# A decoder layer on one core: context and feed-forward matrices laid out on the host, without TensorE transposes of them

## The chip, the cores and the metric

The kernel runs on one NeuronCore of a Trainium2 chip. The metric is device time in microseconds (us) of one execution. The engines are named as the profile names them: PE is TensorE (PEld its weight loads), DVE is VectorE, ACT is ScalarE, POOL is GpSimd, SP is SyncE, whose queue issues every DMA here.

## The reference

One decoder layer in float32 over x of 16 x 256 x 512 (16 batches of 256 tokens). A gated long convolution, a second long convolution of context products (32 heads of 8 channels) and a feed-forward pair with quantised weights and activations, each followed by a layer norm. Cut to what is computed:

```python
x = layernorm(x + hyena(x, ...))                       # l = 16, b = 256, d = 512
x = layernorm(x + xattn(ctx, ctx, x, ssm_kernel, D))   # k = v = ctx, q = x
x = layernorm(x + ffn(x, w1, w2))

def xattn(k, v, q, ssm_kernel, D):          # B, 256, 512 -> B, 32 heads, 8, 512
    kv = einsum('bhil,bhjl->bijhl', k_, v_)
    out = causal_conv(kv, ssm_kernel) + kv * D
    return einsum('bijhl,bhil->bjhl', out, q_)

def ffn(x, w1, w2):                         # 512 -> 2048 -> 512
    return bitlinear(gelu(bitlinear(x, w1)), w2)

def bitlinear(x, w):
    rms = rsqrt(mean(w * w))
    w_quant = clip(round(w * rms), -1, 1) / rms
    scale = 127 / max(abs(x), axis=-1)
    return (clip(round(x * scale), -128, 127) / scale) @ w_quant.T
```

## The kernel before

The program has two blocks with a barrier between them. `hyena_block` computes the first sub-layer in two halves of the tokens; `heads_block` computes the second and third sub-layers head by head. No scheduler orders anything: each engine's instructions stand in the order in which its function is written, and semaphores alone tie the engines together.

**The end of `hyena_block`.** In the second half 16 output rows (`t` = 0 to 15, each a tile of 128 x 512) are multiplied out by PE (`out_part`), added to the residual and normalised by DVE and POOL (`res_stat`, `res_norm`), and stored to a scratch tensor. `res` has four buffers: SP loads the residual of row R+3 only when the store of row R-1 has landed, then stores row R (L287, L292). Among these rows the feed-forward matrices are made ready in eight parts of 1 MB, four of `w1` and four of `w2`: ACT scales and rounds a part (`round_part`, L757), DVE clips it (`clip_part`, L959), PE turns it in 16 transposes of 128 x 128 (`turn_part`, L608), and ACT copies the turned part out of PSUM in two pieces (`copy_part`, L768). The matrices were also read once before, for their mean square (`load_stat`). At the end SP fetches what the first heads need: context, Toeplitz tables of the convolution kernel, and x1.

**`heads_block`.** Each engine runs a function `body(n)`, in which it works on several heads at once: the convolution of head n on PE, attention output of head n-1, first feed-forward product of head n-2 (`ffn1`), second of head n-4 (`ffn2`). The context of a later head goes through five steps: SP loads it (`load_ctx`), ACT copies it with each block of 128 tokens reversed (`reverse_ctx`, L1166, 128 x 512), PE turns it into the PSUM bank `ctx_bank` in four transposes (`turn_ctx`, L1395), ACT copies it from there twice side by side into the tile `kx` (`copy_ctx`, L1171, 128 x 1024), and DVE multiplies pairs of channels, one operand from `ctx_bank`, one from `kx`, into `kv` (`far_pairs` L1183, `near_pairs` L1177). `ctx_tok`, `ctx_rev`, `kx`, the Toeplitz tables and one `kv` lie in the memory of a tile named `block_diag`, under which name the profile shows them.

DVE then adds two blocks of `kv` into `kv_sum` (`sum_blocks`, L1674; both operands and the result are in SBUF). PE convolves (L1412), DVE multiplies the results by the query into `z` (`times_q_up` L1691, `times_q_dn` L1700 and L1703), and POOL adds up four planes of `z` (`add_up`: L1830, L1832, L1835, L1839), four times a head, one for each block `tb` of 128 tokens. `z` has two buffers, so DVE's `times_q_up(n, 0)` waits for POOL's `add_up` of block 2 of the head before. POOL also works out two inverse deviations per head (`rstd_of_att` from L1846, `rstd_of_out` from L1857, which waits for DVE's `mean_of_out`, L1770). DVE's order around the change is:

```python
times_q_up(n, 0); times_q_dn(n, 0)
products_first(n + 1)        # far_pairs
products(n + 1)              # near_pairs
mean_of_out(n - 5); finish(n - 4)
attend(n - 1)                # L1715, waits for PE's turn_back, L1472
...
sum_blocks(n + 1)            # kv_sum
```

Of the kernel before, what the change touches and what calls it, by code (L numbers as in the profile page):

```python
# [52 lines left out]
def hyena_block(nc, w, early, dram):  # L53
# [24 lines left out]
    with ExitStack() as ctx:  # L78
# [130 lines left out]
        part_turned = sem("part_turned")  # L209
# [12 lines left out]
        PART_AT = {1 + i: i for i in range(2 * PARTS)}  # L222
        CTX_AT, PAIRS_AT = 11, 12
# [49 lines left out]
        with nc.Block() as block:  # L273
            @block.sync
            def _(sp):
# [50 lines left out]
                def part_source(i):  # L326
                    if i < PARTS:
                        return dram["w1"].rearrange("(q n p) d -> p q n d", p=P, q=PARTS)[:, i, :, :]
                    return dram["w2"][(i - PARTS) * P:(i - PARTS + 1) * P, :]

                def part_target(i, tile):
                    return tile.rearrange("p (n d) -> p n d", d=D) if i < PARTS else tile
# [82 lines left out]
                for hf in range(HALF):  # L415
                    if hf + 1 == HALF:
# [34 lines left out]
                    for t in range(T):  # L451
# [8 lines left out]
                        if hf + 1 == HALF and t == CTX_AT + 1:  # L460
                            sp.wait_ge(early["ctx_reversed"], 1)
                            sp.dma_start(early["ctx_tok"][:, 0, :], dram["ctx"][:, 2 * HD:3 * HD, :]).then_inc(early["ctx_loaded"][0], 16)

            @block.tensor
            def _(pe):
# [131 lines left out]
                def turn_part(i):  # L597
                    pe.wait_ge(clipped, i + 1)
                    low = view(part_raw[i].bitcast(F16), 0, (2, F))
                    for hh in range(2):  # L600
                        if i >= 2:
                            pe.wait_ge(part_done, 2 * (i - 2) + hh + 1)
                        elif hh == 0:
                            pe.wait_ge(ch_copied, 4 * HALF * DC)
                        out = turn_bank[2 * (i % 2) + hh][:, :, :].rearrange("p a b -> p (a b)").bitcast(F16)
# [3 lines left out]
                        last.then_inc(part_turned, 1)  # L609

                def turn_first_ctx():
                    pe.wait_ge(early["ctx_reversed"], 1)
                    pe.wait_ge(part_done, 2 * (2 * PARTS - 2) + 1)
                    for lb in range(LB):
                        last = nc.tensor.transpose(turn_bank[0][:, lb, :], early["ctx_rev"][:, 0, lb * P:(lb + 1) * P], w["ident"][:, :])
                    last.then_inc(early["ctx_turned"], 1)

                def convolve_first(tb):

                    if tb == 0:  # L620
                        pe.wait_ge(early["toep_loaded"][0], 32)
                        pe.wait_ge(early["kv_done"], 1)
                        pe.wait_ge(part_done, 2 * 2 * PARTS)
# [11 lines left out]
                for hf in range(HALF):  # L635
# [26 lines left out]
                    for t in range(T):  # L662
                        out_part(hf * T + t, range(DC) if t >= PARTIAL else [DC - 1])
                        if hf + 1 == HALF and t in PART_AT:
                            turn_part(PART_AT[t])
                        if hf + 1 == HALF and t == CTX_AT:
                            turn_first_ctx()
# [7 lines left out]
            def _(act):  # L675
# [83 lines left out]
                def copy_part(i):  # L759
                    for hh in range(2):  # L760
                        act.wait_ge(part_turned, 2 * i + hh + 1)
                        bank = turn_bank[2 * (i % 2) + hh][:, :, :].rearrange("p a b -> p (a b)").bitcast(F16)
                        if i < PARTS:
                            out = view(w["w1_t"], (4 * i + 2 * hh) * P, (P, 2), (F, DC), (1, P))
                        else:
                            out = view(w["w2_t"], hh * (FC // 2) * D + (i - PARTS) * P, (D, FC // 2), (1, P))
                        src = view(bank, 0, (DC * P, 2), (P, DC), (1, P)) if i < PARTS else view(bank, 0, (P, FC // 2), (1, P))
                        nc.scalar.activation(out, src, ACT.Copy, bias=-HALF_ONE).then_inc(part_done, 1)  # L768
# [31 lines left out]
                for i in range(2 * PARTS):  # L800
                    if i + 2 < 2 * PARTS:
                        round_part(i + 2)
                    copy_part(i)
                for h in range(2):
                    act.wait_ge(early["ctx_loaded"][h], 16)
                    reverse_blocks(nc, early, h).then_inc(early["ctx_reversed"], 1)
                act.wait_ge(early["ctx_turned"], 1)
                copy_twice(nc, early["kx"], turn_bank[0][:, :, :].rearrange("p a b -> p (a b)")).then_inc(early["kx_done"], 1)

            @block.vector  # L810
            def _(dve):
# [149 lines left out]
                def first_pairs():  # L961
                    dve.wait_ge(early["kx_done"], 1)
                    turned = turn_bank[0][:, :, :].rearrange("p a b -> p (a b)")
# [1001 lines left out]
```

## Time and profile before

| what | us |
|---|---|
| median of 3 timed runs | 1036.88 (1036.31 to 1039.31) |
| span of the profiled execution, from its first to its last instruction | 1030.8 |
| difference of the two, what lies around the span | 6.1 |
| `hyena_block`, from the start to the barrier | 0 to 457 |
| of it, the 16 output rows of the second half | 395 to 457 |
| `heads_block`, first heads | 457 to 539.5 |
| `heads_block`, 25 heads at an even pace of 16.95 us | 539.5 to 963.4 |
| last heads and the rest of the feed-forward work | 963.4 to 1030.8 |

An engine's busy time says how full it is, not that it sets the pace: that is read from which wait ends last. A row of the timeline gives the start, the duration, the engine, the line and the tile, and in brackets the idle time of the engine just before it with what ended it.

### The profile page before, as it was taken

To read this page: it belongs to the slowest core of one execution; us is meant where nothing else is said; L and a number is where in the kernel's file an instruction comes from. 1 tells how busy PE (TensorE), PEld (TensorE's weight loads), DVE (VectorE), ACT (ScalarE), POOL (GpSimd) and SP (SyncE) were. 2 spreads that over 40 slices of the span, in tenths; PEclk is the share of its full clock that TensorE was granted. 3 is DMA by queue.
4 is the path that set the end of the run, shared out by engine and by line. 5 is a ranking of instruction groups with operands and counts; after the bars stand their busy time and mean duration, and the time that the engine had idled before them with its cause. 6 is when DMAs were issued, how large, how long until landed. Compare 5 with 4: busy or idle time off the path is not lost.

```text
span 1030.8 us, 14820 instructions
## 1 busy us (share of the span) xinstructions
PE 977.3 (95%) x4555; PEld 582.6 (57%) x4555; DVE 813.1 (79%) x1539; ACT 617.1 (60%) x759; POOL 569.0 (55%) x890
## 2 busy tenths in 40 slices
PE   3899999999999999988999999999999999999985
PEld 2455555544455554546666666666666666666641
DVE  6977985786554656666999898989889898989872
ACT  5755544202565657413676767777777777777674
POOL 5410410132000002439989888989898989898861
PEclk9999999999999999989999999999999999999997
DMA  9323655365576679453454646464646464544333
GB/s 320 77 62 123 183 169 168 117 197 172 165 251 208 204 245 310 146 166 86 86 129 106 144 105 146 103 148 99 150 101 149 103 141 110 134 114 111 77 73 81
DMA packets 186924, 148.89 MB, mean 144 GB/s; under 512 B 100501, under 2 KB 141497, under 8 KB 184825
## 3 DMA queue, kind: packets, MB, share of 16 engines
q1 hardware_dynamic: 186872, 148.26, 53.2%
q8 instruction: 26, 0.43, 0.2%
q14 instruction: 26, 0.20, 0.1%
HBM read 93.49 MB, written 33.77 MB: 123 GB/s over the span
## 4 chain that ended last, share of the span: by engine, by line
POOL 36%; DVE 7%; issue 5%; PE 5%; ACT 1%; POOLq 1%; DMA 0%; DVEq 0%; ACTq 0%
POOL sum L1830 15%; POOL sum L1832 8%; POOL att L1839 4%; POOL sum L1835 3%; PE conv_bank L1412 3%; DVE kv L1177 2%; POOL a_rstd L1849 1%; DVE block_diag L1177 1%; POOL o_rstd L1860 1%; DVE z L1700 1%; PE hq_bank L1481 1%; PE back_bank L1500 1%; POOL a_shift L1851 1%; POOL a_rstd L1846 1%; POOL o_shift L1862 1%
## 5 line engine op out<-in xcount | busy, mean ns | idle before, releaser
L1830 POOL TENSOR_TENSOR sum<-z 128x640 f32<-128x640 f32 x128 | 204.9, 1601 | 3.1 <-DVE z L1703 3.1
L845 DVE SCALAR_TENSOR_TENSOR conv_all<-u,taps,conv_all 128x1024 f32<-128x1024 f32 x92 | 122.4, 1331 | 91.3 <-ACT conv_all L716 89.4
L1412 PE MATMUL conv_bank<-block_diag 128*128 128x288 f32 x508 | 140.0, 416 | 3.6 <-ACT conv_bank L1569 1.9
L1412 PE MATMUL conv_bank<-kv,block_diag 128*128 128x288 f32 x512 | 137.5, 407 | 2.6 <-ACT conv_bank L1569 1.5
L1481 PE MATMUL hq_bank<-x_lo,hq_t 128*128 128x512 f16 x512 | 123.2, 386 | 4.0 <-DMA hq_t<-hq_int 4.0
L1691 DVE TENSOR_TENSOR z<-conv_bank,qx 128x512 f32<-128x512 f32 x128 | 88.0, 687 | 43.4 <-POOL att L1839 29.7
L708 ACT ACTIVATE u<-slot_bank,bias,unscale 128x1024 f32<-128x1024 f32 x46 | 55.4, 1205 | 108.5 <-PE slot_bank L517 82.5
L1832 POOL TENSOR_TENSOR sum<-sum 128x320 f32<-128x320 f32 x128 | 112.4, 878 | 10.0
L1412 PEld LDWEIGHTS conv_bank<-block_diag 128*128 128x128 f32 x508 | 96.7, 196 | 31.0 <-ACT conv_bank L1569 2.4
L554 PE MATMUL slot_bank<-wout_t,y 128*128 128x512 f32 x256 | 112.8, 594 | 0.0
L1412 PEld LDWEIGHTS conv_bank<-kv,block_diag 128*128 128x128 f32 x512 | 94.1, 190 | 29.3 <-DVE z L1703 2.6
L517 PE MATMUL slot_bank<-x_lo,w_hi 128*128 128x512 f16 x384 | 91.1, 379 | 3.3 <-DVE x_lo L833 3.3
L1055 POOL TENSOR_SCALAR r_rstd<-r_meanvar 128x1 f32<-128x1 f32 x32 | 19.7, 615 | 133.3 <-DVE r_meanvar L869 133.3
L517 PE MATMUL slot_bank<-x_hi,w_hi 128*128 128x512 f16 x384 | 91.1, 379 | 1.7 <-ACT x_hi L688 0.8
L517 PE MATMUL slot_bank<-x_hi,w_lo 128*128 128x512 f16 x384 | 91.0, 379 | 0.0
L1754 DVE TENSOR_REDUCE g_max<-g 128x1 f32<-128x512 f32 x128 | 86.3, 676 | 5.2 <-ACT g L1617 5.2
L1481 PEld LDWEIGHTS hq_bank<-x_lo,hq_t 128*128 128x128 f16 x512 | 50.7, 99 | 64.6 <-DMA hq_t<-hq_int 4.5
L554 PEld LDWEIGHTS slot_bank<-wout_t,y 128*128 128x128 f32 x256 | 47.6, 190 | 54.3 <-issue 53.8
L1617 ACT ACTIVATE g<-back_bank,x_unscale 128x512 f32<-128x512 f32 x64 | 43.8, 684 | 57.6 <-PE back_bank L1500 57.6
L1578 ACT ACTIVATE hq_f<-g,h_scale 128x1024 f32<-128x1024 f32 x64 | 73.5, 1148 | 5.8 <-DVE h_scale L1749 5.8
L1839 POOL TENSOR_TENSOR att<-sum 128x128 f32<-128x128 f32 x128 | 65.2, 510 | 10.4 <-POOL sum L1835 0.8
L1700 DVE TENSOR_TENSOR z<-conv_bank,qx 128x384 f32<-128x384 f32 x128 | 69.3, 541 | 0.0
(187 smaller groups left out, 1775.8 us busy)
## 6 DMA issues: line engine op xcount, KB each, us to landing
x_quad<-in_w SPq DMA_DIRECT2D x10, 1024.0 KB, 8.0
v_scratch<-conv_all SPq DMA_DIRECT2D x16, 512.0 KB, 3.3
c_scratch<-v_tok SPq DMA_DIRECT2D x8, 1024.0 KB, 5.3
y<-c_scratch SPq DMA_DIRECT2D x8, 1024.0 KB, 4.9
res<-in_x SPq DMA_DIRECT2D x32, 256.0 KB, 3.0
x_scratch<-res SPq DMA_DIRECT2D x32, 256.0 KB, 3.2
block_diag<-in_ctx SPq DMA_DIRECT2D x32, 256.0 KB, 5.0
block_diag<-ssm_scratch SPq DMA_DIRECT2D x32, 256.0 KB, 4.0
```

The source lines that it names most:

```text
L517: last = nc.tensor.matmul(slot_bank[n % 2][:, q, :], wt[:, dc, e * P:(e + 1) * P], xt[:, dc, cols], start=(j == 0 and dc == 0), stop=(j == ...
L554: last = nc.tensor.matmul(slot_bank[R // 2 % 2][:, R % 2, :], y[:, cc, t, :], w["wout_t"][:, cc, :], start=(cc == 0), stop=(cc == DC - 1))
L845: ins = nc.vector.scalar_tensor_tensor(out=acc, in0=(u_first[kind] if n < 3 else u)[:, t0 + tap:t0 + tap + T // 2, :].rearrange("p t b -> ...
L1412: last = nc.tensor.matmul(view(conv_bank[tb % 2][:, hh, :], 0, (ROW64, T // 2), (1, PAIRS)), toep[:, head.buf, window * P:(window + 1) * P ...
L1481: last = nc.tensor.matmul(hq_bank[:, :], hq_t[:, fc, :], w["w2_t"][:, fc, :], start=(fc == 0), stop=(fc == FC - 1))
L1578: nc.scalar.activation(hq_f[:, half], g[:, half], ACT.Copy, scale=h_scale[:, 0:1], bias=LOW_HALF).then_inc(hq_rounded, 1)
L1691: nc.vector.tensor_tensor(view(z[:, b, :, :], 0, (4 * PLANE, T), (PLANE + 1, 4), (1, HD)), view(conv, 0, (ROW64, T), (HD, 4), (1, HD)), vi ...
L1700: nc.vector.tensor_tensor(view(z[:, b, :, :], DN, (4 * PLANE, T), (PLANE, 3), (1, HD)), view(conv, HD, (ROW64, T), (HD, 3), (1, HD)), view ...
L1754: nc.vector.tensor_reduce(g_max[:, k:k + 1], g[:, k * 512:(k + 1) * 512], AX_X, ALU.max, apply_absolute_value=True).then_inc(g_maxed, 1)
L1830: nc.gpsimd.tensor_tensor(sum2[:, :, :], z[:, b, :, 0:half], z[:, b, :, half:2 * half], ALU.add).then_inc(sum2_done, 1)
L1832: nc.gpsimd.tensor_tensor(sum1[:, :, :], sum2[:, :, 0:PLANE], sum2[:, :, PLANE:half], ALU.add).then_inc(sum1_done, 1)
L1839: nc.gpsimd.tensor_tensor(att[:, head.buf, tb, :].rearrange("p (t j) -> p t j", j=HD), sum1[:, :, DN:PLANE], sum1[:, :, 0:HD], ALU.add).th ...
```

## The change

The host hands over the context already reversed, turned and doubled (`ctx_turned`, 512 KB for a head in place of 256 KB), and both feed-forward matrices transposed. In `heads_block` SP loads a head's context straight into `kx`, which has two buffers now, and ACT copies one of the two copies into `ctx_bank`, so that DVE's products read the same two places as before; `turn_ctx`, `reverse_ctx` and `copy_ctx` are gone. At the end of `hyena_block` a clipped part is narrowed by ACT from SBUF to SBUF in one instruction of 128 x 2048 (`narrow_part`), and `turn_part` and `copy_part` are gone. The first head's products move from row 12 to row 9. The parts of `w1` are now rows of 8 KB for each partition and those of `w2` four runs of 2 KB; before it was the other way round.

```diff
-        PART_AT = {1 + i: i for i in range(2 * PARTS)}
-        CTX_AT, PAIRS_AT = 11, 12
+        PAIRS_AT = 9
...
                 def part_source(i):
                     if i < PARTS:
-                        return dram["w1"].rearrange("(q n p) d -> p q n d", p=P, q=PARTS)[:, i, :, :]
-                    return dram["w2"][(i - PARTS) * P:(i - PARTS + 1) * P, :]
+                        return dram["w1_t"][i * P:(i + 1) * P, :]
+                    return dram["w2_t"].rearrange("(q n p) e -> p q n e", p=P, q=PARTS)[:, i - PARTS, :, :]
...
-                            sp.dma_start(early["ctx_tok"][:, h, :], dram["ctx"][:, heads, :]).then_inc(early["ctx_loaded"][h], 16)
+                            sp.dma_start(early["kx"][:, h, :], dram["ctx_turned"][h]).then_inc(early["kx_loaded"][h], 16)
...
-                        if hf + 1 == HALF and t == CTX_AT + 1:
-                            sp.wait_ge(early["ctx_reversed"], 1)
-                            sp.dma_start(early["ctx_tok"][:, 0, :], dram["ctx"][:, 2 * HD:3 * HD, :]).then_inc(early["ctx_loaded"][0], 16)
+                        if hf + 1 == HALF and t == PAIRS_AT + 1:
+                            sp.wait_ge(early["kv_done"], 1)
+                            sp.dma_start(early["kx"][:, 0, :], dram["ctx_turned"][2]).then_inc(early["kx_loaded"][0], 16)
...
-                        for j in range(FC // 2):
-                            fc = hh * FC // 2 + j
-                            last = nc.tensor.transpose(out[:, j * P:(j + 1) * P], low[:, fc * P:(fc + 1) * P], w["ident16"][:, :])
...
+                def narrow_part(i):
+                    act.wait_ge(clipped, i + 1)
+                    if i == 0:
+                        act.wait_ge(slot_full, HALF * NSLOT)
+                    out = (x_hi, x_lo)[i // PARTS][:, i % PARTS, :]
+                    nc.scalar.activation(out, view(part_raw[i].bitcast(F16), 0, (2, F)), ACT.Copy, bias=-HALF_ONE).then_inc(part_done, 1)
...
-def reverse_blocks(nc, early, buf):
...
+def copy_ctx_once(nc, bank, kx):
+
+    return nc.scalar.copy(view(bank, 0, (HD, LB * T), (1, HD)), view(kx, 0, (2 * HD, LB * T), (1, HD)))
...
+                def load_kx(head):
+                    sp.wait_ge(kv_done, head.back(2).count(1, 1))
+                    sp.dma_start(kx[:, head.buf, :], dram["ctx_turned"][head.c]).then_inc(kx_loaded[head.buf], 16)
...
-                    if n.back(-2).exists():
-                        turn_ctx(n.back(-2))
...
-                    copy_twice(nc, kx, ctx_bank[:, :]).then_inc(kx_done, 1)
+                def bank_ctx(head):
+                    act.wait_ge(kx_loaded[head.buf], head.loads())
+                    act.wait_ge(kv_done, head.back(1).count(1, 1))
+                    copy_ctx_once(nc, ctx_bank[:, :], kx[:, head.buf, :]).then_inc(ctx_banked, 1)
```

On PE, from the end of one `body` to the second piece of the next, `heads_block` had these rows (`back_bank<-ident` turns x1, `ctx_bank<-ident` the context, `hq_bank` is `ffn2`):

```order
L1412 MATMUL conv_bank<-block_diag 128x8x36 x6
L1407 MATMUL back_bank<-ident,block_diag 128x128 x4
L1395 MATMUL ctx_bank<-ident,block_diag 128x128 x4
L1412 MATMUL conv_bank<-kv,block_diag 128x8x36 x2
L1481 MATMUL hq_bank<-x_lo,hq_t 128x512 x8
```

In the changed kernel the same place reads so:

```order
L1368 MATMUL conv_bank<-block_diag 128x8x36 x6
L1363 MATMUL back_bank<-ident,block_diag 128x128 x4
L1368 MATMUL conv_bank<-kv,block_diag 128x8x36 x2
L1437 MATMUL hq_bank<-x_lo,hq_t 128x512 x8
L1368 MATMUL conv_bank<-kv_sum,block_diag 128x8x36 x2
```

Four transposes a head are gone, and nothing else on PE has another place. On SP, from one head's transpose of the quantised activations (`xq_t`) to the transposes of the next stage (`hq_t`), the loads stood so before:

```order
L1354 DMA_TRANSPOSE xq_t<-xq_int 128x4x128
L1320 DMA block_diag<-x_scratch 128x1x512
L1320 DMA x_res<-x_scratch 128x1x512
L1335 DMA block_diag<-ssm_scratch 128x512
L1336 DMA block_diag<-ssm_scratch 128x2x128
L1320 DMA block_diag<-in_ctx 128x1x512
L1358 DMA_TRANSPOSE hq_t<-hq_int 128x8x128 x2
```

And now:

```order
L1321 DMA_TRANSPOSE xq_t<-xq_int 128x4x128
L1292 DMA block_diag<-in_ctx_turned 128x1024
L1288 DMA block_diag<-x_scratch 128x1x512
L1288 DMA x_res<-x_scratch 128x1x512
L1302 DMA block_diag<-ssm_scratch 128x512
L1303 DMA block_diag<-ssm_scratch 128x2x128
L1325 DMA_TRANSPOSE hq_t<-hq_int 128x8x128 x2
```

The context load is twice as large and stands first of the five. On ACT, at the end of `hyena_block`, two parts and the first head's context took these rows before (L757 rounds a part, L768 copies a turned one):

```order
L757 ACTIVATE u<-u,rms 128x2048
L768 ACTIVATE x_lo<-conv_bank 128x8x128 x2
L757 ACTIVATE conv_all<-conv_all,rms 128x2048
L768 ACTIVATE x_lo<-conv_bank 128x8x128 x6
L1166 COPY block_diag<-block_diag 128x512 x2
L1171 COPY block_diag<-conv_bank 128x1024
```

Now the first context copy stands after the third part, and the rows are these (L730 rounds, L737 narrows, L1135 fills the bank):

```order
L737 ACTIVATE x_hi<-conv_all 128x2048
L1135 COPY conv_bank<-block_diag 128x512
L730 ACTIVATE w_lo<-w_lo,rms 128x2048
L737 ACTIVATE x_hi<-conv_all 128x2048
L730 ACTIVATE u<-u,rms 128x2048
L737 ACTIVATE x_lo<-w_hi 128x2048
```

The first head's copy moved from behind the eighth part to behind the third.

## Rows read from the trace of the kernel before

**Rows 1.** The page: the chain that ended last, shares by engine.

```profile
POOL 36%; DVE 7%; issue 5%; PE 5%; ACT 1%; POOLq 1%; DMA 0%; DVEq 0%; ACTq 0%
```

**Rows 2.** 25 heads: length; busy PE, PEld, DVE, ACT, POOL; clock; DMA share; GB/s.

```profile
539.51:963.36 423.85, 423.85 (x2001) 279.34 (x2001) 382.68 (x826) 309.69 (x400) 375.66 (x600) 1.00 0.53 122
```

**Rows 3.** Timeline of PE between two heads.

```profile
803.87 0.60 PE L1395 MATMUL ctx_bank<-ident,block_diag 128*128 128x128 f32 x4
804.31 1.14 PE L1412 MATMUL conv_bank<-kv,block_diag 128*128 128x288 f32 x4
```

**Rows 4.** Waits in the 25 heads: us in total, times, longest.

```profile
DVE z L1691 <- POOL att L1839: 25.8, 25, 1.3
...
POOL o_rstd L1857 <- DVE o_mv L1770: 20.8, 25, 1.3
...
DVE x L1715 <- PE back_bank L1472: 2.5, 7, 0.5
```

**Rows 5.** Timeline of POOL over three heads.

```profile
802.37 1.00 POOL L1839 TENSOR_TENSOR att<-sum 128x128 f32<-128x128 f32 x1
...
806.28 0.46 POOL L1839 TENSOR_TENSOR att<-sum 128x128 f32<-128x128 f32 x1
...
810.90 0.19 POOL L1857 TENSOR_TENSOR o_rstd<-o_mv,eps_col 128x1 f32<-128x1 f32 x1 [0.80 <-DVE o_mv L1770]
...
827.91 0.19 POOL L1857 TENSOR_TENSOR o_rstd<-o_mv,eps_col 128x1 f32<-128x1 f32 x1 [0.82 <-DVE o_mv L1770]
...
844.81 0.19 POOL L1857 TENSOR_TENSOR o_rstd<-o_mv,eps_col 128x1 f32<-128x1 f32 x1 [0.82 <-DVE o_mv L1770]
```

**Rows 6.** Timeline of DVE over the same heads.

```profile
802.30 0.75 DVE L1674 TENSOR_TENSOR kv_sum<-kv 128x576 f32<-128x576 f32 x1
...
806.77 0.69 DVE L1691 TENSOR_TENSOR z<-conv_bank,qx 128x512 f32<-128x512 f32 x1 [1.12 <-POOL att L1839]
...
810.57 0.17 DVE L1770 BATCH_NORM_AGGREGATE o_mv<-o_stats 128x2 f32<-128x6 f32 x1
...
812.45 0.69 DVE L1715 TENSOR_TENSOR x<-back_bank,x_res 128x512 f32<-128x512 f32 x1 [0.34 <-PE back_bank L1472]
...
829.13 0.69 DVE L1715 TENSOR_TENSOR x<-back_bank,x_res 128x512 f32<-128x512 f32 x1
```

**Rows 7.** Waits in the first heads, 487 to 539.6 us.

```profile
POOL a_rstd L1846 <- DVE a_mv L1720: 1.7, 2, 1.5
POOL o_rstd L1857 <- DVE o_mv L1770: 1.3, 1, 1.3
POOL sum L1830 <- DVE z L1703: 1.1, 3, 0.5
...
DVE x L1715 <- PE back_bank L1472: 0.9, 2, 0.5
```

**Rows 8.** ACT's groups by line from 500 to 1030 us.

```profile
L1171 ACT COPY block_diag<-ctx_bank 128x1024 f32<-128x1024 f32 x28 | 28.5, 1017 | 0.0
...
L1166 ACT COPY block_diag<-block_diag 128x512 f32<-128x512 f32 x26 | 15.9, 611 | 0.0
```

**Rows 9.** All engines and the DMA from 392 to 409.6 us, columns as in group 2.

```profile
392.00:409.60 17.60, 17.24 (x96) 9.24 (x95) 11.79 (x19) 11.74 (x10) 4.96 (x6) 1.00 1.04 358
```

**Rows 10.** Timeline of SP's queue at the first output rows.

```profile
400.18 0.32 SPq L292 DMA_DIRECT2D x_scratch<-res  x1
...
409.65 0.33 SPq L287 DMA_DIRECT2D res<-in_x  x1
```

**Rows 11.** Timeline of DVE, fourth output row.

```profile
409.09 0.69 DVE L865 TENSOR_TENSOR res<-slot_bank,res 128x512 f32<-128x512 f32 x1 [4.69 <-DMA res<-in_x]
```

**Rows 12.** DMA issues of the whole run: KB each, median us to landing.

```profile
block_diag<-in_ctx SPq DMA_DIRECT2D x32, 256.0 KB, 5.0
...
conv_all<-in_w SPq DMA_DIRECT2D x3, 1024.0 KB, 9.0
...
w_hi<-in_w SPq DMA_DIRECT2D x1, 1024.0 KB, 6.9
```

More of the change, by code:

```diff
@@ L757, in round_part, with bank_first_ctx @@
                     nc.scalar.activation(part_raw[i], part_raw[i], ACT.Copy, scale=rms[:, m:m + 1], bias=LOW_HALF).then_inc(rounded, 1)
[L759 to L768, printed above, removed]
+                def narrow_part(i):
[4 more added lines that the diff above has]
+                    nc.scalar.activation(out, view(part_raw[i].bitcast(F16), 0, (2, F)), ACT.Copy, bias=-HALF_ONE).then_inc(part_done, 1)
+                def bank_first_ctx():
+                    act.wait_ge(early["kx_loaded"][0], 16)
+                    act.wait_ge(ch_copied, 4 * HALF * DC)
+                    copy_ctx_once(nc, turn_bank[0][:, :, :].rearrange("p a b -> p (a b)"), early["kx"][:, 0, :])\
+                        .then_inc(early["ctx_banked"], 1)
                 norm_first(0)
@@ L802, in _ @@
                         round_part(i + 2)
[L803 to L808, printed above, removed]
+                    narrow_part(i)
+                    if i == 2:
+                        bank_first_ctx()
             @block.vector
@@ L1320, in load @@
                     return lambda: sp.dma_start(tile[:, head.buf, :], src).then_inc(loaded[head.buf], 16)
-                def load_ctx(head):
-                    start = load("ctx", ctx_tok, head, ctx_loaded)
-                    sp.wait_ge(ctx_reversed, head.back(2).count(1, 1))
-                    start()
+                def load_kx(head):
+                    sp.wait_ge(kv_done, head.back(2).count(1, 1))
+                    sp.dma_start(kx[:, head.buf, :], dram["ctx_turned"][head.c]).then_inc(kx_loaded[head.buf], 16)
                 def load_x1(head):
@@ L1362, in body @@
                     h1, h3 = n.back(1), n.back(3)
-                    if n.c == 0:
-                        load_ctx(n.back(-3))
+                    if n.c >= 1 and n.back(-2).exists():
+                        load_kx(n.back(-2))
                     if n.back(-2).exists():
@@ L1388, in _ @@
             def _(pe):
-                def turn_ctx(head):
-                    pe.wait_ge(ctx_reversed, head.count(1, 1))
-                    if head.c >= 1:
-                        pe.wait_ge(kv_done, head.back(1).count(1, 1))
-                    for lb in range(LB):
-                        last = nc.tensor.transpose(ctx_bank[:, lb * P:(lb + 1) * P], ctx_rev[:, head.buf, lb * P:(lb + 1) * P], w["ident"][:, :])
-                    last.then_inc(ctx_turned, 1)
                 def turn_x1(head):
@@ L1955 @@
         dram[short] = nc.dram_tensor(f"in_{short}", a.shape, _mybir.dt.from_np(a.dtype), kind="ExternalInput").ap()
+    for short, a in laid_out(inputs, _np).items():
+        arrays[f"in_{short}"] = a
+        dram[short] = nc.dram_tensor(f"in_{short}", a.shape, _mybir.dt.from_np(a.dtype), kind="ExternalInput").ap()
     dram["out"] = nc.dram_tensor("out_0", (T, B, D), F32, kind="ExternalOutput").ap()
```

91 lines of the change are left out of this document (29 added, 62 removed).

## The prediction

> **What bounds the kernel now.** I read the chain of work that ended last first: POOL holds 36% of the span in it and PE 5% [rows 1]. That does not fit the second view, the busy time over 25 heads at an even pace: there PE is busy for all of its 423.85 us, which is 16.95 us a head, at the full granted clock (1.00, the 2.4 GHz level), and POOL for 375.66 [rows 2]. So two engines claim the pace, and the change takes work from only one of them. The third view, the waits of the same stretch, decides. POOL waits for one thing that counts, DVE's `o_mv`, 20.8 us in 25 heads or 0.83 a head. DVE waits 25.8 us, 1.03 a head, for POOL's `att`, and only 2.5 us, 0.10 a head, for PE [rows 4].
>
> These waits close into a ring without PE in it. In the timeline POOL ends an `att` at 806.28 + 0.46 = 806.74 [rows 5]; DVE's next `z` starts at 806.77 because of it, and the pieces that follow on DVE (`z`, both products) end with `o_mv` at 810.57 + 0.17 = 810.74 [rows 6]; POOL resumes at 810.90 with `o_rstd` [rows 5], and after its `add_up` calls the ring starts again. POOL's wait of 0.83 us lies inside the ring: DVE's leg of about 4.1 us is longer than what POOL can do meanwhile. The rest of a head, 16.95 - 0.83 = 16.12 us, is POOL's own work and its stalls. The stall is seen in the same rows: the `att` at 802.37 took 1.00 us, the next one 0.46, and DVE's `kv_sum` ran from 802.30 to 803.05 over the long one [rows 5, 6]. That is 0.54 us.
>
> PE reaches this ring only through `x<-back_bank`, where some heads wait 0.34 us (812.45) and others not at all (829.13) [rows 6]. The ring took 827.91 - 810.90 = 17.01 us with that wait in it and 844.81 - 827.91 = 16.90 us without [rows 5].
>
> The Trainium skill bears on the stall ("SBUF — State Buffer", section "Who interferes with whom"): a VectorE instruction with two SBUF inputs contends with a GpSimd instruction that reads SBUF, and the second to start is blocked. The trace agrees: `kv_sum` adds two SBUF blocks, and 0.46 us became 1.00. By the rule the stall stays, since `kv_sum` does; the sum below rests on the rows alone.
>
> **The change, part by part.**
>
> *Four transposes a head off PE.* From the first of them to the next instruction PE takes 804.31 - 803.87 = 0.44 us [rows 3]. That is PE's saving, 11 us over 25 heads, if PE alone set the pace. Since the ring runs in 16.90 us when PE keeps out of it, I take 16.95 - 16.90 = 0.05 us a head, 25 x 0.05 = 1.3 us. Bounds: nothing, because the ring's heads range up to 17.01, and 0.10 a head (all that DVE waits for PE [rows 4]), 2.5 us. PE's 0.4 us turn into waits of PE for `z`.
>
> The Trainium skill gives a figure for such transposes ("TensorE: Matmul & The Clock Gate", section "Part 4: PE-mode transpose"): about 275 ns each in a kernel. Four in a row would then cost an estimated 1.1 us a head. The starts in the rows show 0.44, as the transposes overlap; by the page's figure PE would save 27 us over 25 heads, by the rows 11, and by the ring 1.3.
>
> *ACT, per head.* The reversing copy (0.61 us) and the doubling copy (1.02) go [rows 8]; a copy of 128 x 512 from SBUF to PSUM comes. The trace has no copy of that kind: between the 0.61 of a 128 x 512 copy and the 1.02 of 128 x 1024 I take 0.61, the nearest in size. ACT is busy 309.69 of 423.85 us [rows 2] and ends no wait of the ring, so this is worth nothing either way; what covers it is 4.6 us of ACT's idle time a head. The new copy stands where the reversing copy stood, a head ahead of its products. It waits for the load and for the products before it. Were either late, `round_xq`, `pack_xq` and `copy_x1` queue behind it on ACT, and PE's `ffn1` and DVE's `z` wait for those.
>
> *SP and the DMA queue, per head.* The context load doubles to 512 KB and passes x1, the residual and two Toeplitz loads. It waits for products that ran a step earlier, so SP should not stop there. The DMA share is 0.53 [rows 2], and 256 KB more a head of 16.95 us are 15 GB/s on 122. The old load took 5.0 us to land [rows 12]; the new one is wanted most of a head later. Taken as nothing; if all 256 KB delayed the ring they would cost 262 KB / 358 GB/s [rows 9] = 0.7 us a head.
>
> *First heads, 457 to 539.5 us.* Two ACT copies and 0.44 us of PE leave each head. POOL's idle time there beyond the ring's own 0.83 is 1.7 + (1.3 - 0.83) + 1.1 = 3.3 us, which is the most that can come back; DVE's own waits for PE are 0.9 us [rows 7]. DVE feeds POOL and has little other idle time, so I take the nearer row, 0.8 us. Bounds 0 and 3.3.
>
> *End of the first block.* 128 half-precision transposes leave PE and ACT's 16 copies become 8. The price of an ACT instruction of 128 x 2048 with a stride is not shown, but ACT does not pace the rows: DVE's fourth row waited 4.69 us for its residual [rows 11], and SP could load the next one at 409.65 only, 9.5 us after it had issued the store at 400.18 [rows 10]. In between the DMA engines are full: share 1.04 and 358 GB/s from 392 to 409.6 us [rows 9]. Every later row hangs on SP's store and load one after the other, so what lands later at 409.6 shifts the block's end. The change adds 2 x 256 KB ahead of that store: 524 KB / 358 GB/s = 1.5 us. The three pieces of `w2` ahead of it come as 2 KB runs now. Before, pieces in 8 KB runs landed after 6.9 us in one case, and in mixed runs after 9.0 [rows 12], under different loads; the bytes are the same. I take 0.4 us, between 0 and 1 for all three, as the queue was full either way. Together +1.9 us, bounds 0 (if the transfers catch up before the store) and 2.5. The third context load, also doubled, is issued two rows earlier and lands within a row's time; the first products at row 9 take the place of idle DVE time, as they did at row 12. If ACT's bank copy came late there, DVE would stop at row 9 and hold the rows behind it; on ACT it stands behind the third part, well ahead of that row.
>
> **Sum.** Against the profiled span of 1030.8 us: -1.3 (ring) - 0.8 (first heads) + 1.9 (end of the first block) = -0.2, a span of 1030.6. The timed median lies 6.1 us above the span (1036.88), so 1036.7 us. By the bounds the forecast's own range is 1036.88 - 2.5 - 3.3 + 0 = 1031.1 to 1036.88 + 2.5 = 1039.4; the corner at the bottom needs three terms at their ends, and I put the case itself at 1034.0 to 1039.0.
>
> **The rivals.**
>
> *PE sets the pace.* For it: PE has no idle time in 25 heads [rows 2]. Against it: the ring, and DVE's 0.10 us of waiting for PE a head. If POOL and DVE were only keeping step, each head would run in 16.95 - 0.44 = 16.51 us, and 25 heads and about three before them would give 28 x 0.44 = 12.3 us: 1036.88 - 12.3 + 1.9 = 1026.5. It is decided by whether POOL's 16.12 + 0.83 us can shrink with PE; I see nothing in it that PE could give back beyond 0.1. Chance 0.08.
>
> *Slower, by the DMA queue at 392 to 409.6 us.* The store issued at 400.18 lands later by more than the bytes say, because the context and the short runs share the full queue with the Toeplitz loads and the last piece of `w2` comes right behind. If the rate fell to half of 358 GB/s for the added 524 KB, these cost 2.9 us and the short runs 1: +3.9, with nothing back in the heads 1040.8. It decides the sign from a slip of 3.1 us plus whatever the heads give back. Against it: the queue moved 358 GB/s in that very stretch. Chance 0.10.
>
> *Quicker first heads and no slip.* If all of POOL's 3.3 us in the first heads come back, and the doubled loads are worked off before the store matters, the sum is -1.3 - 3.3 + 0 = -4.6: 1032.3. For it: ACT's doubling copy lies in front of `seed`, for which PE waits in those heads. Against it: DVE's waits for PE are 0.9 us in all [rows 7]. Chance 0.12.
>
> **How the numbers follow.** The forecast has 0.70. About 0.3% (3.1 us) is what a measurement of this kernel can tell from no change: 1033.8 to 1040.0. Faster comes from the first rival (0.08), most of the third (0.09) and the lower edge of the forecast (0.02); slower from most of the second (0.08) and the upper edge of the forecast (0.01); the rest, 0.72, is the same. The range from 1033.0 to 1039.5 leaves out the first rival (0.08), the upper part of the second (0.06) and the lower part of the third (0.05).
>
> **What would show it.** PE gets waits for DVE's `z` (in the group of `conv_bank` from block 3 of a head) of some 0.3 to 0.4 us a head, where it had none; the distance between two `o_rstd` is 16.90, and the wait before it stays 0.8; one POOL instruction a head is still half a microsecond long under `kv_sum`; SP's load after the first row's store comes at about 411.5 in place of 409.65, and the barrier at about 459. The forecast is wrong if that distance falls well below 16.85 (then PE was the pace), if SP waits for `kv_done` or ACT for the context load in the heads, or if `kv_sum` moves so that POOL's large addition starts first and DVE is the one held up, which would make a head longer.

## The result and the profile after

| | changed | before, timed beside it | ratio (95% interval) |
|---|---|---|---|
| first timing, medians of 16 and 16 runs | 1031.58 us | 1036.76 us | 0.9958 (0.9942 to 0.9974) |
| a second timing of the same two kernels | 1031.30 us | 1034.51 us | 0.9973 (0.9958 to 0.9988) |

The change makes the kernel faster by some 3 to 4 us. The forecast, 1036.7 with a range from 1033.0 to 1039.5, was too high. The profiled execution has a span of 1025.3 us, 5.5 below that of before.

In the 25 even heads (columns as in [rows 2]) the length is 421.27 in place of 423.85 us, 16.85 a head in place of 16.95:

```profile
537.94:959.21 421.27, 419.43 (x1905) 267.22 (x1904) 377.91 (x826) 288.56 (x376) 372.82 (x600) 1.00 0.56 139
```

PE is no longer busy for the whole stretch: 419.43 of 421.27. In [rows 2] it was, to the hundredth. That equality is the first sign of what follows. Alone it would not do, because PE's busy time can stretch: `both_moves` below does the same work of PE in 412.86 us.

PE between two heads, as in [rows 3], turns x1 and goes straight on to the convolution:

```profile
698.57 0.60 PE L1363 MATMUL back_bank<-ident,block_diag 128*128 128x128 f32 x4
699.00 1.14 PE L1368 MATMUL conv_bank<-kv,block_diag 128*128 128x288 f32 x4
```

The waits of the 25 heads, as in [rows 4] (us in total, times, longest):

```profile
DVE z L1635 <- POOL att L1783: 32.4, 25, 1.4
...
POOL o_rstd L1801 <- DVE o_mv L1714: 21.0, 25, 1.3
PEld conv_bank L1368 <- DVE z L1647: 13.3, 24, 0.7
```

POOL's wait is what it was, 0.83 us a head in the even ones. DVE's wait for `back_bank` (2.5 us in [rows 4]) is gone, and PE's weight load has got a longer one for DVE's `z`, 13.3 / 25 = 0.53 us a head.

The timeline of POOL, as in [rows 5], and then that of DVE, as in [rows 6]:

```profile
537.94 0.19 POOL L1801 TENSOR_TENSOR o_rstd<-o_mv,eps_col 128x1 f32<-128x1 f32 x1 [1.27 <-DVE o_mv L1714]
...
706.31 0.19 POOL L1801 TENSOR_TENSOR o_rstd<-o_mv,eps_col 128x1 f32<-128x1 f32 x1 [0.83 <-DVE o_mv L1714]
...
714.71 0.92 POOL L1783 TENSOR_TENSOR att<-sum 128x128 f32<-128x128 f32 x1
...
723.17 0.19 POOL L1801 TENSOR_TENSOR o_rstd<-o_mv,eps_col 128x1 f32<-128x1 f32 x1 [0.83 <-DVE o_mv L1714]
...
959.21 0.19 POOL L1801 TENSOR_TENSOR o_rstd<-o_mv,eps_col 128x1 f32<-128x1 f32 x1 [0.83 <-DVE o_mv L1714]
```

```profile
707.51 0.68 DVE L1659 TENSOR_TENSOR x<-back_bank,x_res 128x512 f32<-128x512 f32 x1
...
714.57 0.75 DVE L1618 TENSOR_TENSOR kv_sum<-block_diag 128x576 f32<-128x576 f32 x1
```

The `att` under `kv_sum` takes 0.92 us here, 0.84 to 0.92 over the 25 heads, and `x<-back_bank` starts without a wait. Before the change the stall did not always fall on `att`: in 12 of the 25 heads `kv_sum` came so late that POOL's next large addition ran into it and took 2.1 us in place of 1.55. The fences show one such head of the kernel before (DVE, then POOL), and POOL's two groups in the 25 heads, before and after:

```profile
819.52 0.95 DVE L1674 TENSOR_TENSOR kv_sum<-block_diag 128x576 f32<-128x576 f32 x1
```

```profile
819.81 2.06 POOL L1830 TENSOR_TENSOR sum<-z 128x640 f32<-128x640 f32 x1
```

```profile
L1830 POOL TENSOR_TENSOR sum<-z 128x640 f32<-128x640 f32 x100 | 161.2, 1612 | 0.0
...
L1839 POOL TENSOR_TENSOR att<-sum 128x128 f32<-128x128 f32 x100 | 52.0, 520 | 8.2 <-POOL sum L1835 0.8
```

```profile
L1774 POOL TENSOR_TENSOR sum<-z 128x640 f32<-128x640 f32 x100 | 154.6, 1546 | 0.0
...
L1783 POOL TENSOR_TENSOR att<-sum 128x128 f32<-128x128 f32 x100 | 56.1, 561 | 8.2 <-POOL sum L1779 0.8
```

Together they are 213.2 us before and 210.7 after. These 2.5 us are nearly all of the 2.6 that the 25 heads gained, though the change gives POOL the same instructions.

On ACT the one copy that replaces those of [rows 8] takes 0.59 us:

```profile
L1135 ACT COPY ctx_bank<-block_diag 128x512 f32<-128x512 f32 x27 | 16.0, 593 | 0.0
```

At the first output rows the DMA engines are as full as in [rows 9], the fourth row waits 0.5 us longer than in [rows 11], and SP's load behind the first store, at 409.65 in [rows 10], comes at 410.15. The fences show the window, SP's queue and DVE:

```profile
392.00:409.60 17.60, 17.33 (x41) 7.41 (x39) 11.30 (x19) 14.93 (x9) 4.95 (x6) 1.00 1.04 357
```

```profile
400.36 0.43 SPq L290 DMA_DIRECT2D x_scratch<-res  x1
...
410.15 0.33 SPq L285 DMA_DIRECT2D res<-in_x  x1
```

```profile
409.58 0.69 DVE L837 TENSOR_TENSOR res<-slot_bank,res 128x512 f32<-128x512 f32 x1 [5.23 <-DMA res<-in_x]
```

The barrier is where it was, 457.15 (first instruction of POOL behind it) against 457.23. The first `o_rstd` comes 1.5 us sooner after it, and what follows the 25 heads is 1.4 us shorter up to the last `o_rstd`. One part of the latter is seen in the last product of `hq_bank`, here before and after (columns as in [rows 2]):

```profile
1017.10:1023.70 6.60, 6.51 (x16) 2.19 (x16) 0.00 (x0) 0.81 (x1) 0.93 (x4) 0.55 0.52 119
```

```profile
1012.80:1018.20 5.40, 5.32 (x16) 1.73 (x16) 0.00 (x0) 0.81 (x1) 0.91 (x4) 0.68 0.63 146
```

The same 16 matmuls take 6.51 us at a mean granted clock of 0.55 and 5.32 at 0.68. The change does not touch them. Both times PE had waited 4.0 us for a DMA just before.

### The profile page after: what moved, and what is told of

It reads as the page before. It is cut to its first block, busy times and chain, and to the rows that moved or that the text cites. A ratio compares the mean times of both kernels' runs of the same rounds, so it can differ in the third digit from the quotient of the medians.

```text
span 1025.3 us, 14148 instructions
## 1 busy us (share of the span) xinstructions
PE 960.8 (94%) x4299; PEld 556.5 (54%) x4299; DVE 806.4 (79%) x1539; ACT 588.7 (57%) x719; POOL 565.5 (55%) x889
## 4 chain that ended last, share of the span: by engine, by line
POOL 38%; DVE 7%; issue 6%; PE 3%; ACT 1%; POOLq 1%; DMA 0%; DVEq 0%; ACTq 0%
POOL sum L1774 15%; POOL sum L1776 9%; POOL att L1783 5%; POOL sum L1779 3%; DVE kv L1146 2%; POOL a_rstd L1793 1%; POOL o_rstd L1804 1%; PE conv_bank L1368 1%; DVE z L1644 1%; DVE block_diag L1146 1%; PE hq_bank L1437 1%; POOL a_shift L1795 1%; POOL a_rstd L1790 1%; POOL o_shift L1806 1%; POOL o_rstd L1801 0%
## 5 line engine op out<-in xcount | busy, mean ns | idle before, releaser
L1774 POOL TENSOR_TENSOR sum<-z 128x640 f32<-128x640 f32 x128 | 198.9, 1554 | 2.0 <-DVE z L1647 2.0
L1368 PEld LDWEIGHTS conv_bank<-block_diag 128*128 128x128 f32 x508 | 94.2, 192 | 36.7 <-DVE z L1647 10.5
L1783 POOL TENSOR_TENSOR att<-sum 128x128 f32<-128x128 f32 x128 | 69.2, 541 | 10.4 <-POOL sum L1779 0.8
```

The costliest lines, as they stand in the source:

```text
L1368: last = nc.tensor.matmul(view(conv_bank[tb % 2][:, hh, :], 0, (ROW64, T // 2), (1, PAIRS)), toep[:, head.buf, window * P:(window + 1) * P ...
L1774: nc.gpsimd.tensor_tensor(sum2[:, :, :], z[:, b, :, 0:half], z[:, b, :, half:2 * half], ALU.add).then_inc(sum2_done, 1)
L1783: nc.gpsimd.tensor_tensor(att[:, head.buf, tb, :].rearrange("p (t j) -> p t j", j=HD), sum1[:, :, DN:PLANE], sum1[:, :, 0:HD], ALU.add).th ...
```

## The experiments

Ratios are to the kernel before, timed beside each run, with the 95% interval. Two theories stood against each other. **Ring:** POOL and DVE set the pace and PE is out of it, as the prediction had it; PE's 0.44 us are worth only what DVE waited for them. **PE:** PE set the pace, and takes back what its transposes cost until something else holds. A third question was whether the 1.5 and 1.4 us at the ends belong to the change.

**1. Less work on PE (`pe_less`).**

```diff
-                    for lb in range(LB):
+                    for lb in range(LB if head.c < 1 else 1):
```

> The changed kernel, but from the second head on only one of the four 128x128 transposes of x1 is done (so most of q stays stale and the result is not the reference's); PE loses another 0.33 us a head. If the ring of POOL and DVE sets the pace of the 25 even heads (16.85 us from o_rstd to o_rstd), nothing moves: 16.85, within 0.02. If PE sets the pace, a head falls to about 16.5 and the kernel by 8 us.

Measured: 421.29 / 25 = 16.85 us a head. PE idles 9 us in the stretch and nothing else moves (the whole kernel: 0.9979, 0.9954 to 1.0003). After the change PE is out of the pace.

```profile
546.65:967.94 421.29, 412.41 (x1831) 257.81 (x1830) 377.95 (x826) 288.39 (x376) 373.03 (x600) 1.00 0.56 139
```

**2. PE's load put back (`pe_more`).**

```diff
-                    for lb in range(LB):
+                    for lb in 2 * list(range(LB)):
```

> The changed kernel with the four transposes of x1 done twice in each head (the same values again): PE has before's amount of work, in another place, DVE, ACT and SP have after's. If what the 25 heads gained came from PE, a head goes back from 16.85 to 16.92 to 16.97, and 2 to 3 us are lost. If it came from ACT or from kv_sum's length, a head stays at 16.85.

Measured: 423.83 / 25 = 16.95, and the time of the kernel before (ratio 1.0013, 0.9990 to 1.0035), although DVE, ACT and SP do what they do in the changed kernel. PE is full again to the hundredth, as the window shows, and the chain that ended last, below it, now runs through PE:

```profile
542.99:966.82 423.83, 423.83 (x2002) 279.38 (x2001) 382.49 (x826) 289.45 (x376) 375.61 (x601) 1.00 0.55 138
```

```profile
PE 48%; POOL 3%; DVE 2%; ACT 1%; issue 1%; DMA 0%; POOLq 0%; DVEq 0%; ACTq 0%
```

So what the heads gained is PE's. POOL, too, is busy for 375.61 us again, as before (375.66 [rows 2]; 372.82 in the changed kernel): its longer stalls are back with PE's load. For the same pace the chain of before read POOL 36% and PE 5% [rows 1].

**3. The ring opened, in both kernels (`omv_before`, `omv_after`).** DVE works out `o_mv` before the two products. The semaphore waits for its inputs move up with it, ahead of `times_q_dn`; DVE does not stop at them.

```diff
                         times_q_up(n, 0)
-                        times_q_dn(n, 0)
-                    if n.back(-1).exists():
-                        products_first(n.back(-1))
                     if n.back(5).exists():
                         dve.wait_ge(o_steps, n.back(5).count(3, 2))
...
+                    if n.exists():
+                        times_q_dn(n, 0)
+                    if n.back(5).exists():
+                        mean_of_out(n.back(5))
+                    if n.back(-1).exists():
+                        products_first(n.back(-1))
                     if n.back(-1).exists():
                         products(n.back(-1))
-                    if n.back(5).exists():
-                        mean_of_out(n.back(5))
```

> The kernel before, with the same one move of o_mv on DVE. If the ring set the pace there only just ahead of PE (16.95 against PE's 16.95 of work), the move gives nothing or up to 0.1 us a head: 16.85 to 16.95, 1034 to 1037 us; POOL's wait for o_mv goes, and DVE and POOL wait for PE in its place. If PE was not near the pace at all, it gives as much here as on the changed kernel, 5 to 9 us.

> The changed kernel, with DVE's bn_aggr for o_mv put ahead of the two products in place of behind them (same work, same result). If the ring sets the pace, POOL's wait of 0.83 us before o_rstd goes, and a head falls until the next bound, PE's own 16.5 us or a wait that moves to a_rstd: 16.5 to 16.65, 25 heads give 5 to 9 us, 1023 to 1027 us. If PE sets the pace, a head stays at 16.85 and the time at 1031.6.

Before: 423.78 / 25 = 16.95, ratio 0.9997 (0.9975 to 1.0019). POOL's wait for `o_mv` is gone, and nothing is gained, with PE full:

```profile
541.97:965.75 423.78, 423.78 (x2002) 279.33 (x2000) 408.47 (x826) 314.18 (x400) 373.31 (x601) 1.00 0.53 123
```

After the change the same move gives 418.20 / 25 = 16.73 a head and 1028.45 us (0.9922, 0.9895 to 0.9949). The opened ring is thus shorter than 16.95, and that settles it for the kernel before: PE held it, and the ring with its wait of 0.83 us was not what ended a head. The gain after the change is less than expected: DVE is busy for 406.97 us where it was 377.91, because `kv_sum` now takes 1.98 us. The fences show the window, then POOL, then DVE:

```profile
542.83:961.03 418.20, 417.92 (x1904) 265.73 (x1902) 406.97 (x826) 293.06 (x377) 373.33 (x601) 1.00 0.56 140
```

```profile
702.26 1.55 POOL L1775 TENSOR_TENSOR sum<-z 128x640 f32<-128x640 f32 x1
```

```profile
702.44 1.98 DVE L1618 TENSOR_TENSOR kv_sum<-kv 128x576 f32<-128x576 f32 x1
```

POOL's large addition had started 0.18 us earlier, and this time DVE was the one held up.

**4. The stall under `kv_sum` (`sum_small`, `sum_moved`).**

```diff
-                    nc.vector.tensor_tensor(kv_sum[:, head.buf, :, :], kv[head.buf][:, 0:T, :], kv[head.buf][:, T:2 * T, :], ALU.add).then_inc(kv_summed, 1)
+                    n = T if head.c < 3 else 1
+                    nc.vector.tensor_tensor(kv_sum[:, head.buf, 0:n, :], kv[head.buf][:, 0:n, :], kv[head.buf][:, T:T + n, :], ALU.add).then_inc(kv_summed, 1)
```

> The changed kernel, but from the fourth head on DVE's kv_sum adds one of 16 rows (the rest of kv_sum stays stale, the result is not the reference's). It keeps its place and its semaphores. If POOL's stall under kv_sum is a term of the ring, a head falls from 16.85 by about 0.5 us of stall, until PE's own work of 16.95 - 0.44 = 16.51 us ends it: 16.4 to 16.55, and att has no instruction of 1 us any more. If the stall is not on the path, a head stays at 16.85.

Measured: 412.77 / 25 = 16.51 (the whole kernel: 0.9859, 0.9811 to 0.9908), PE full once more:

```profile
539.98:952.75 412.77, 412.77 (x1901) 268.32 (x1900) 374.18 (x826) 290.78 (x376) 362.36 (x601) 1.00 0.58 142
```

Both bounds are now measured: with before's transposes PE needs 16.95 us a head, without them 16.51 (0.44 less, as the prediction read from [rows 3]), and the ring stands between them at 16.85. `sum_moved` tried to keep the full sum and lose the stall, by taking `kv_sum` from its place and putting it right behind `o_mv`, beside POOL's small instructions:

```diff
                         mean_of_out(n.back(5))
+                    if n.back(-1).exists():
+                        sum_blocks(n.back(-1))
...
-                    if n.back(-1).exists():
-                        sum_blocks(n.back(-1))
```

> The changed kernel with DVE's kv_sum moved from the end of a head to just behind o_mv, where POOL runs the four small instructions of o_rstd (1.06 us) and no large addition; same work, same result. If POOL's stall under kv_sum is the part of the ring that can go, a head falls from 16.85 to PE's 16.51, at most 16.6, and 25 heads give 6 to 8.5 us: 1023 to 1026 us. If DVE's finish and attend, now 0.75 us later, make POOL wait for a_mv instead, a head stays between 16.7 and 16.9.

A miss, for a reason that neither expectation named: 422.93 / 25 = 16.92 a head and no gain (0.9999, 0.9976 to 1.0021). The stall only moved to `o_rstd`, a POOL instruction of 128 x 1, which takes 0.67 us in place of 0.19 (POOL, then DVE):

```profile
733.86 0.67 POOL L1801 TENSOR_TENSOR o_rstd<-o_mv,eps_col 128x1 f32<-128x1 f32 x1 [0.82 <-DVE o_mv L1714]
```

```profile
733.72 0.76 DVE L1618 TENSOR_TENSOR kv_sum<-kv 128x576 f32<-128x576 f32 x1
```

**5. The two parts of the change apart (`ctx_alone`, `w_alone`).** `ctx_alone` is the changed kernel with `turn_part` and `copy_part`, the plain loads of the matrices and the first products at row 12 put back; `w_alone` is the kernel before with the loads and `narrow_part` of the change.

```diff
...
-                    narrow_part(i)
-                    if i == 2:
-                        bank_first_ctx()
+                    copy_part(i)
+                bank_first_ctx()
```

> The context part of the change alone: context turned by the host and copied once into PSUM in all heads, but the two feed-forward matrices turned on PE and copied by ACT as before, with the first products at row 12 again. If the gain of the heads (1.5 us in the first ones, 2.6 in the 25 even ones) comes from the context alone and the matrices do nothing, it runs like the changed kernel: 16.85 us a head and a first o_rstd 80.8 us behind the barrier, 1031 to 1033 us. If the doubled context loads do cost time ahead of the barrier and the plain matrix loads pay it back, the barrier comes 1 to 2 us later than 457.2 here, 1033 to 1035 us.

> The matrix part alone: the kernel before with both feed-forward matrices turned by the host (no half-precision transposes, eight narrowing copies on ACT), the context as before. If the matrices do nothing to the time, 1036 to 1038 us, the barrier at 457.2, 16.95 us a head. If they pay back what the doubled context costs at the end of the first block, the barrier comes 1 to 2 us earlier, near 455.5, and 1035 us.

Measured: `ctx_alone` 421.17 us for 25 heads and a ratio of 0.9971 (0.9947 to 0.9994); `w_alone` 423.82 and 0.9997 (0.9977 to 1.0017). The gain is that of the context, and the matrices bring nothing that the times show. The expected sooner barrier of `w_alone` did not come: its stretch from row 16's addition to the barrier was one of the longest (63.1 us, below).

**6. Runs as they come (`before_again`, `after_again`, `after_timed`, `w2_runs`).** The first three are the two kernels as they are. `w2_runs` reads the second matrix in runs of 8 KB:

```diff
-                    return dram["w2_t"].rearrange("(q n p) e -> p q n e", p=P, q=PARTS)[:, i - PARTS, :, :]
+                    return dram["w2_t"][(i - PARTS) * P:(i - PARTS + 1) * P, :]
```

> The kernel before once more, for the spread of its stages: 16.95 us a head in the 25 even ones within 0.01. If the 1.5 us of the first heads and the 1.4 of the last ones belong to the change, this profile shows 82 to 82.5 from the barrier to the first o_rstd and 62.1 behind the 25 heads again; if they are the spread of the granted clock behind waits of PE, either can come out up to 1.5 us shorter.

> The changed kernel once more, for the spread of its stages: 16.85 us a head within 0.01. If the stages at either end belong to the change, 80.8 us from the barrier to the first o_rstd and 60.8 behind the 25 heads again; if they are spread of the granted clock, up to 82 and 62.2, with a last product of hq_bank between 4.0 and 6.7 us.

> The changed kernel once more, timed over five rounds. If only the 25 heads gained (0.10 us each) and the rest is spread, 2.6 us below the kernel before, a ratio of 0.9975; if the first block, first heads and last head gained as the first profile showed, 4.4 to 5.5 us, 0.995 to 0.996. If the first block costs 2 us more with the matrices from the host, the sum is -0.5 us, 0.9995.

> The changed kernel with the second matrix laid out by the host so that each of its four pieces is read in runs of 8 KB in place of 2 KB. From the residual addition of row 16 to the barrier the profiles with matrices turned by the host took 60.7 to 64.0 us (six, mean 62.6), those that turn them on PE 60.0 to 60.7 (three). If the 2 KB runs cost this, it falls to 60 to 61 us and the whole to about 1029.5 us; if it is the lower rate of requests on other queues or chance, it stays at 61 to 64 and 1031 to 1032.

What the profiles have, in us, from the starts of DVE's residual addition in row 16 (the first of the 16 rows of the second half), of POOL's first instruction behind the barrier, and of `o_rstd`:

| kernel | row 16 to barrier | barrier to first `o_rstd` | from 25 heads later to the last `o_rstd` | last product, start to end |
|---|---|---|---|---|
| before | 60.7 | 82.3 | 62.1 | 6.5 |
| before_again | 60.0 | 81.4 | 61.9 | 6.3 |
| w_alone | 63.1 | 81.2 | 61.7 | 6.0 |
| after | 60.7 | 80.8 | 60.8 | 5.3 |
| after_again | 61.4 | 81.3 | 61.8 | 6.4 |
| after_timed | 59.9 | 81.9 | 60.8 | 5.3 |
| ctx_alone | 60.0 | 81.6 | 62.2 | 6.7 |
| w2_runs | 61.5 | 82.3 | 61.9 | 6.5 |

The heads with the old context handling take (82.3 + 81.4 + 81.2) / 3 = 81.6 us from the barrier to the first `o_rstd`, those with the new one (80.8 + 81.3 + 81.9 + 81.6 + 82.3) / 5 = 81.6. So the 1.5 us of the first comparison is spread. (The single times of `before_again` and `after_again`, 1033.80 and 1035.70 us, even stand the other way round.) So is the end: its length goes with the last product, which took 6.0 to 6.5 us with the old context handling and 5.3 to 6.7 with the new one.

The first column asks for more. In the five profiles in which PE turns the matrices (before, `before_again`, `omv_before`, `ctx_alone`, `ctx_both`) it lies between 60.0 and 60.7, 60.2 in the mean; in the eleven with matrices from the host between 59.9 and 64.0, 62.1 in the mean. In eight of these eleven at least one residual behind the fourth row lands late and holds DVE back by more than 2 us, in none of the five. In `pe_less` the one whose load was issued at 445.20 held it back by 3.46 us where its neighbours did by 0.6 to 2.1:

```profile
450.02 0.69 DVE L837 TENSOR_TENSOR res<-slot_bank,res 128x512 f32<-128x512 f32 x1 [3.46 <-DMA res<-in_x]
```

`w2_runs` does not mend it (61.5 us, 1033.35 in the median, 0.9986 with 0.9958 to 1.0014). What makes these loads late is not shown, and the times of whole kernels do not show the 1.9 us, as the next pair says.

**7. Both moves on DVE (`both_moves`, `ctx_both`).** With `o_mv` early POOL has 0.7 us a head to spare (between 540 and 960 us of `omv_after` it waits 9.3 us for `a_mv` and 7.7 us for `z`), so it may be the one held up. `kv_sum` goes ahead of the third maximum of `g`, 0.6 us earlier; `ctx_both` is the same with the matrices turned on PE. The cut shows the move of `kv_sum`; that of `o_mv` is the one of experiment 3.

```diff
+                    if n.back(-1).exists():
+                        sum_blocks(n.back(-1))
                     if h2.exists():
                         max_of_g(h2, 2)
-                    if n.back(-1).exists():
-                        sum_blocks(n.back(-1))
-                    if h2.exists():
                         max_of_g(h2, 3)
```

> The changed kernel with o_mv ahead of the products and kv_sum ahead of the third maximum of g, 0.6 us earlier on DVE, so that it starts before POOL's large addition and not under it; same work, same result. With o_mv early POOL waits 0.7 us a head, so a stall of POOL under kv_sum is free, and DVE is no longer held up for 1.2 us: a head falls from 16.73 to PE's 16.51, 25 heads give 8.5 us against the changed kernel, about 1023 us. If DVE is still the one held up (kv_sum near 2 us), a head stays at 16.7 to 16.75 and the time at 1028.

> The two moves on DVE with the context from the host, but the two matrices turned on PE as before. Heads as in both_moves, 16.51 to 16.6. If plain matrix loads cost the first block 2 us, the residual addition of row 16 stands 60.0 to 60.7 us ahead of the barrier and the time is 1 to 2 us below both_moves; if not, the two are the same within 1 us.

Measured: `both_moves` 1023.76 us, 0.9897 (0.9869 to 0.9925), `ctx_both` 1024.28, 0.9895 (0.9871 to 0.9920). A head takes 412.86 / 25 = 16.51, PE is full, and `kv_sum` is back at 0.75 us while `att` takes 1.07. The first fence is the window, the next POOL, the last DVE, all of `both_moves`:

```profile
543.60:956.46 412.86, 412.86 (x1902) 268.37 (x1901) 380.06 (x826) 292.36 (x377) 378.16 (x601) 1.00 0.58 142
```

```profile
701.19 1.07 POOL L1783 TENSOR_TENSOR att<-sum 128x128 f32<-128x128 f32 x1
```

```profile
701.20 0.75 DVE L1618 TENSOR_TENSOR kv_sum<-kv 128x576 f32<-128x576 f32 x1
```

This version beats both kernels, with the reference's work. It is worth 0.44 us a head against the kernel before: all that the transposes cost PE. With the matrices turned on either side the time is the same.

## Why the prediction was wrong

**The step that failed** is "the ring runs in 16.90 us when PE keeps out of it", with "I see nothing in it that PE could give back beyond 0.1" behind it. PE set the pace before. The 16.90 came from one head without DVE's wait for PE; the 18 such heads among the 25 take 16.82 to 17.04, 16.93 in the mean, and the ring by itself takes 16.85. Those heads were not free of PE, because the stall, which the prediction counted with POOL's own work, hung on it: held back by PE for 0.16 to 0.52 us in seven heads, DVE starts `kv_sum` later against POOL, and the stall is 2.5 / 25 = 0.10 us a head longer than after the change (the two groups of POOL above). How a wait in one head carries over to the next was not followed. The two bounds lay 0.10 us apart, PE at 16.95 and the ring at 16.85, and the change put PE below the ring. Its gain in the heads is the distance of the two, 423.85 - 421.27 = 2.6 us, and not 1.3. The rival "PE sets the pace" was right on the pace and wrong on the price: it took the whole 0.44 us, as if nothing stood behind PE. The bound was in sight: all of DVE's waiting for PE, 2.5 us [rows 4], was the gain, (423.85 - 2.5) / 25 = 16.85. The prediction had this as the far end of its first term and took half of it.

**The test that I set for myself was a poor one.** A fall "well below 16.85" was to show PE as the pace. With a second bound at 16.85 the distance could not fall further, whoever had set it. `omv_before` and `pe_more` ask it properly: take the other bound away, or put the load back.

**End of the first block, +1.9.** By size this term was the furthest off. It did not come out as predicted. SP's load behind the first store slipped by 0.5 us and the rows made it up. Over the profiles a part of it is there: that load comes (13.10 + 12.21 + 12.56) / 3 = 12.6 us behind row 16's addition where the first block is as before (before, `before_again`, `omv_before`), and 13.2 to 14.0, in the mean 13.6, in the nine profiles with the changed one. That is 1.0 us for a term of 1.9. The kernels with one part alone do not tell bytes from runs: 13.0 and 13.7 us with the doubled context (`ctx_alone`, `ctx_both`), 14.5 with the matrices (`w_alone`), 12.8 with runs of 8 KB (`w2_runs`). The rest of the longer first column lies in later rows, which the prediction did not name. The times show neither: the two timings give 2.8 us (1 - 0.9973) and 4.4 us (1 - 0.9958) of 1036.8, where the heads alone give 2.6, and `both_moves` and `ctx_both` agree. A net cost of 1.9 us would leave 0.7 us of those 2.6, a ratio of 0.9993, outside both intervals. Whether the matrices cost something there that comes back elsewhere, or the profiles are too few, stays open.

**First heads, -0.8, and the last ones, nothing.** Neither can be told from spread in eight profiles. So the forecast's own sum of -0.2 becomes -2.6 with the ring's term as measured and the other two at nothing, which is a ratio of 0.9975: inside the second timing's interval, and just past the edge of the first one's.

**The span.** I took the 6.1 us between median and span for what lies around a span. The runs put 1.8 us around it (1027.13 for the profiled 1025.3). By the same 1.8 the profiled execution of before took 1032.6 us, a quick one of a spread from 1032.24 to 1042.16; that of the changed kernel was the quickest of its 16, which made a difference of 5.5 look like a match for the first timing.

**What held.** POOL's wait of 0.83, the stall of half a microsecond under `kv_sum`, PE's 0.44 us (one transpose is on record with 273 ns, but four in a row overlap, and a head fell from 16.95 to 16.51 without them), ACT's copy at 0.59 against 0.61, and no wait of SP or ACT for the larger loads were as predicted.

On the stall the Trainium skill ("SBUF — State Buffer", section "Who interferes with whom") says that the order of issue decides who blocks, and the traces agree: `kv_sum` first and `att` takes 0.92 in place of 0.45; POOL's addition first and `kv_sum` takes 1.98 in place of 0.75.

## What to carry to other kernels

Where two loops claim the pace, ask for the length of each with the other one taken away before a price is put on either; an engine that is busy to the hundredth over many periods may be a bound even when the chain of waits hardly passes through it. The busy time alone does not say so: in `omv_after` PE was busy for 417.92 of 418.20 us and still 0.22 us a head above what its work needs (16.73 against 16.51). Putting load on and taking it off does. Relief of the first bound is worth its distance to the second and no more, and a kernel with several bounds between 16.5 and 17 us needs further moves before the relief pays in full: 2.6 us in the 25 heads by itself, 423.85 - 412.86 = 11.0 with two moves on DVE. Compare stages over several profiles before a microsecond at the ends is put down to a change.

## What the runs showed of the hardware

A POOL instruction on one element for each partition is stalled like a large one: 0.67 us in place of 0.19 under a `kv_sum` of 0.76. The stall is the longer the closer the two start: `att` took 0.92 us when it started 0.14 behind `kv_sum` (714.71 and 714.57), and 1.07 when both started together (701.19 and 701.20 in `both_moves`). The last product, 16 matmuls behind a wait of 4.0 us for a DMA, ran at a granted clock of 0.55 before, 0.68 after and 1.00 in `omv_before`, where they were busy for 6.51, 5.32 and 3.61 us:

```profile
1019.50:1024.50 5.00, 3.61 (x16) 1.40 (x16) 0.00 (x0) 1.69 (x3) 1.02 (x4) 1.00 0.76 161
```

The lower values lie between the two levels of 0.50 (1.2 GHz) and 1.00 (2.4 GHz). The difference of up to 2.9 us of PE's time at the end of the kernel goes with the granted clock. In the table above the change does not decide it: 6.4 to 6.7 us stand beside 5.3 with the new context handling.
